# Attention and feed-forward in one kernel: scores in steps of four heads, exponentials over two PSUM banks instead of three

**Trace summary.** One profiled execution on the slowest core, in us unless ns is written; L12 is line 12 of the kernel. 1 busy time (PEld: TensorE's weight loads), 2 busy tenths in 40 slices (PEclk: granted clock), 3 DMA queues, 4 the chain that ended last, 5 costly groups with the idle time before them and its releaser, 6 DMA issues.

```text
span 627.6 us, 9368 instructions
## 1 busy us (share of the span) xinstructions
PE 533.6 (85%) x3584; PEld 165.8 (26%) x3584; DVE 248.8 (40%) x617; ACT 496.1 (79%) x373; POOL 29.3 (5%) x28
## 2 busy tenths in 40 slices
PE   0526719999999998999999998999899989998993
PEld 0322202333223322332223222323133212322231
DVE  3673115624563336523563337334441313131222
ACT  2114807988898988897898889898889999889982
POOL 1020002000110011000110011000200000000000
PEclk9965958999999998999999999999999999999997
DMA  7002240122002100301012100311021100000000
GB/s 204 2 25 101 101 175 2 55 84 80 1 33 103 64 22 1 128 33 60 1 48 89 68 18 13 122 48 39 0 94 59 68 2 2 1 17 1 1 2 18
DMA packets 26814, 31.12 MB, mean 50 GB/s; under 512 B 5392, under 2 KB 14480, under 8 KB 26768
## 3 DMA queue, kind: packets, MB, share of 16 engines
q1 hardware_dynamic: 25472, 29.38, 13.0%
q10 hardware_dynamic: 1296, 1.12, 0.6%
HBM read 3.22 MB, written 10.49 MB: 22 GB/s over the span
## 4 chain that ended last, share of the span: by engine, by line
PE 63%; ACT 12%; issue 11%; SPq 7%; DVE 4%; DMA 2%; DVEq 1%; POOL 0%; ACTq 0%
PE heads_o L480 29%; PE scores L466 16%; ACT probs L614 11%; PE misc L504 7%; SPq L304 3%; PE misc L511 3%; SPq L308 3%; PE misc L492 3%; PE misc L500 1%; PE misc L410 1%; DMA norm_w<-in_kn_w 1%; DMA qk_rows<-post_room 1%; PE scores L426 1%; DVE heads_t L821 1%; SPq L296 1%
## 5 line engine op out<-in xcount | busy, mean ns | idle before, releaser
L614 ACT ACTIVATE probs<-scores 128x1536 f32<-128x1536 f32 x342 | 473.0, 1457 | 86.0 <-PE scores L466 85.3
L480 PE MATMUL heads_o<-probs,v_all 128*9 128x512 f32 x2048 | 267.3, 602 | 17.0 <-DVE heads_t L821 16.7
L466 PE MATMUL scores<-q_stack,k_stack 32*128 32x512 f32 x1024 | 168.7, 498 | 33.8 <-ACT probs L614 23.5
L466 PEld LDWEIGHTS scores<-q_stack,k_stack 32*128 32x128 f32 x1024 | 63.6, 184 | 240.6 <-ACT probs L614 156.9
L480 PEld LDWEIGHTS heads_o<-probs,v_all 128*9 128x9 f32 x2048 | 32.6, 89 | 92.5 <-issue 72.0
L504 PE MATMUL misc<-xT,w_ffn 128*128 128x512 f32 x96 | 55.0, 655 | 1.7 <-DVE xT L778 1.3
L821 DVE STREAM_TRANSPOSE heads_t<-heads_o 128x512 f32<-128x512 f32 x32 | 23.0, 717 | 80.9 <-PE heads_o L480 61.3
L796 DVE SCALAR_TENSOR_TENSOR tanh_gate<-tanh_gate,gate 128x512 f32<-128x512 f32 x24 | 16.6, 693 | 62.5 <-PE misc L504 62.5
L793 DVE COPY gate<-misc 128x512 f32<-128x512 f32 x24 | 16.4, 683 | 52.2 <-PE misc L504 52.2
L511 PE MATMUL misc<-w_ffn,gate 128*128 128x128 f32 x192 | 29.9, 292 | 0.0
L511 PEld LDWEIGHTS misc<-w_ffn,gate 128*128 128x128 f32 x192 | 23.8, 190 | 21.9 <-issue 21.2
(11 more groups left out here) (88 smaller groups left out, 239.0 us busy)
## 6 DMA issues: line engine op xcount, KB each, us to landing
q_stack<-parts SPq DMA_DIRECT2D x112, 64.0 KB, 1.9
k_stack<-parts SPq DMA_DIRECT2D x112, 64.0 KB, 1.9
qk_rows<-parts SPq DMA_DIRECT2D x14, 512.0 KB, 3.4
x_all<-in_x SPq DMA_DIRECT2D x8, 256.0 KB, 5.6
out<-post_room SPq DMA_DIRECT2D x8, 256.0 KB, 2.3
k_stack<-post_room SPq DMA_DIRECT2D x16, 64.0 KB, 1.9
q_stack<-post_room SPq DMA_DIRECT2D x16, 64.0 KB, 1.9
qk_rows<-post_room SPq DMA_DIRECT2D x2, 512.0 KB, 4.9
```

Of the source, the lines that this page charges most:

```text
L466: last = nc.tensor.matmul(scores[:, g % 2, n % GROUP, :], k_stack[rows, i // 2 % 2, q, t * P:(t + 1) * P].bitcast(F32R), q_stack[rows, i % ...
L480: last = nc.tensor.matmul(heads_o[j * VW:j * VW + VC, :], v_all[:, i // 2 * KT + t, 4 * q + j, :], probs[:, g % PRING, pos, :], start=t == ...
L614: nc.scalar.activation(probs[:, g % PRING, 0:some, :], scores[:, g % 2, 0:some, :], ACT.Exp, scale=SCORE_SCALE).then_inc(probs_ready, 1)
```

**Starting point.**

- time, median of 3 runs: 631.54 us (631.09 to 632.98)
- the profiled execution's own time: 629.43 us
- its span in the profile: 627.6 us
- TensorE matmul busy: 533.6 us (85%)
- ScalarE busy: 496.1 us (79%)
- VectorE busy: 248.8 us (40%)
- exponentials (L614) busy, idle before: 473.0 us, 86.0 us
- value matmuls (L480) busy: 267.3 us
- score matmuls (L466) busy: 168.7 us
- mean granted clock of TensorE: 0.953

**Reference program.**

```python
def attention(x):                       # after the layer norm
    qkv = (x @ Wqkv.T + bqkv).reshape(B, S, 3, 16, 8)
    q, k, v = qkv[:, :, 0], qkv[:, :, 1], qkv[:, :, 2]
    q, k = rms_norm(q, qn_w), rms_norm(k, kn_w)
    scores = einsum('bhsd,bhtd->bhst', q, k) / sqrt(8)
    out = einsum('bhst,bhtd->bhsd', softmax(scores), v)
    return out.reshape(B, S, 128) @ Wproj.T + bproj

def ffn(x):                             # integer weights times 1/127
    return (silu(x @ w_gate.T) * (x @ w_up.T)) @ w_down.T

xn = layernorm(x)
out = x + attention(xn) * silu(ffn(xn))
```

**Patch.** The groups become two banks, in a ring of three places (again six PSUM banks), and TensorE does the scores of one whole step, four heads, into two places at a time, signalling after each pair. An exponential covers 1024 elements, and the ring of results has nine places of two banks. Before the scores of step n, TensorE waits until 2n - 1 exponentials are done. A slot is now a step instead of a group: the value matmuls come two slots behind the scores, the jobs hang on slots counted in steps, and in a slot whose value matmuls begin a quad the jobs come ahead of them.

```diff
-GROUP = 3
-GROUPS = -(-BANKS // GROUP)
-PRING = 6
+GROUP = 2
+GROUPS = BANKS // GROUP
+SRING = 3
+PRING = 9
...
-PREP_JOBS = [(1, "xT", 0), (8, "qkv", 0), (10, "qkv", 1), (12, "qkv", 2), (14, "qkv", 3), (24, "kT", 1), (26, "qT", 0)]
-FFN_JOBS = [(3, "gate", 0), (4, "gate", 1), (16, "gate", 2), (22, "up", 0), (28, "up", 1), (30, "up", 2)]
-DOWN_SLOTS = [32, 34, 36, 38]
-POST_SLOT = 6
-TANH_GATE_SLOT = 18
-TANH_Y_SLOT = 40
+PREP_JOBS = [(1, "xT", 0), (6, "qkv", 0), (7, "qkv", 1), (9, "qkv", 2), (10, "qkv", 3), (18, "kT", 1), (20, "qT", 0)]
+FFN_JOBS = [(2, "gate", 0), (3, "gate", 1), (12, "gate", 2), (16, "up", 0), (21, "up", 1), (22, "up", 2)]
+DOWN_SLOTS = [24, 26, 27, 28]
+POST_SLOT = 5
+TANH_GATE_SLOT = 14
+TANH_Y_SLOT = 30
+LAG = 2
...
 def slot_of_step(n):
-    return group_of(4 * n + 3) + 2 + (n % KT == 0)
+    return n + LAG
...
-            def score(g):
-                if g >= 2:
-                    pe.wait_ge(probs_ready, g - 1)
-                for n in banks_of(g):
...
+            def score(n):
+                if n > 0:
+                    pe.wait_ge(probs_ready, 2 * n - 1)
...
+                for j in range(4):
+                    g, at = place_of(4 * n + j)
                     rows = slice(32 * j, 32 * j + 32)
-                    last = nc.tensor.matmul(scores[:, g % 2, n % GROUP, :],
+                    last = nc.tensor.matmul(scores[:, g % SRING, at, :],
                                             k_stack[rows, i // 2 % 2, q, t * P:(t + 1) * P].bitcast(F32R),
                                             q_stack[rows, i % 2, q, :].bitcast(F32R), start=True, stop=True)
-                last.then_inc(scores_ready, 1)
+                    if at == GROUP - 1:
+                        last.then_inc(scores_ready, 1)
...
-            for g in range(ALL_SLOTS):
-                if g < GROUPS:
-                    score(g)
-                while n < ALL_STEPS and slot_of_step(n) <= g:
-                    weigh_v(n)
-                    n += 1
-                for name, u, arg in jobs.at(g):
+            for slot in range(ALL_SLOTS):
+                if slot < ALL_STEPS:
+                    score(slot)
+                i, k = divmod(slot, STEPS)
+                n = slot - LAG
+                if 0 <= n < ALL_STEPS and n % KT > 0:
+                    weigh_v(n)
+                for name, u, arg in jobs.at(slot):
                     if name != "down":
                         job(name, u, arg)
-                i, k = unit_slots(g)
                 if i < UNITS and k in DOWN_SLOTS:
                     down(i, DOWN_SLOTS.index(k))
+                if 0 <= n < ALL_STEPS and n % KT == 0:
+                    weigh_v(n)
...
-                    act.wait_ge(probs_used, (GROUP * (g - PRING) + GROUP - 1) // 4 + 1)
-                some = len(banks_of(g))
-                nc.scalar.activation(probs[:, g % PRING, 0:some, :], scores[:, g % 2, 0:some, :], ACT.Exp,
+                    act.wait_ge(probs_used, (g - PRING) // 2 + 1)
+                nc.scalar.activation(probs[:, g % PRING, :, :], scores[:, g % SRING, :, :], ACT.Exp,
                                      scale=SCORE_SCALE).then_inc(probs_ready, 1)
```

More of the change, by code:

```diff
@@ L44, with first_step, place_of @@
 EXPONENT = 0x7F800000
-PREP_JOBS = [(1, "xT", 0), (8, "qkv", 0), (10, "qkv", 1), (12, "qkv", 2), (14, "qkv", 3), (24, "kT", 1), (26, "qT", 0)]
-FFN_JOBS = [(3, "gate", 0), (4, "gate", 1), (16, "gate", 2), (22, "up", 0), (28, "up", 1), (30, "up", 2)]
-DOWN_SLOTS = [32, 34, 36, 38]
-POST_SLOT = 6
-RMS_SLOTS = {16: (0,), 17: (1, 2), 18: (3, 4)}
-TANH_GATE_SLOT = 18
-TANH_Y_SLOT = 40
[L54 to L67, removed]
+PREP_JOBS = [(1, "xT", 0), (6, "qkv", 0), (7, "qkv", 1), (9, "qkv", 2), (10, "qkv", 3), (18, "kT", 1), (20, "qT", 0)]
+FFN_JOBS = [(2, "gate", 0), (3, "gate", 1), (12, "gate", 2), (16, "up", 0), (21, "up", 1), (22, "up", 2)]
+DOWN_SLOTS = [24, 26, 27, 28]
+POST_SLOT = 5
+RMS_SLOTS = {12: (0,), 13: (1, 2), 14: (3, 4)}
+TANH_GATE_SLOT = 14
+TANH_Y_SLOT = 30
+NEXT_X_SLOT = 30
+STATS_SLOTS = {0: 15, 1: 23}
+LAG = 2
+def first_step(unit):
+    return STEPS * unit
+def place_of(bank):
+    return divmod(bank, GROUP)
 def slot_of_step(n):
-    return group_of(4 * n + 3) + 2 + (n % KT == 0)
+    return n + LAG
 def slot_of_heads(i, q):
@@ L84, in __init__ @@
         for i in range(UNITS):
-            at = first_group(i)
+            at = first_step(i)
             if i + 2 < UNITS:
@@ L89, in __init__ @@
             every += [(at + DOWN_SLOTS[-1], "down", i, 0)]
-        every += [(first_group(i + 1) + POST_SLOT, "proj", i, 0) for i in range(UNITS)]
+        every += [(first_step(i + 1) + POST_SLOT, "proj", i, 0) for i in range(UNITS)]
         every.sort()
@@ L114, in attention_ffn @@
         qk_rows = nc.dram_tensor("qk_rows", (UNITS, 2, 2, P, UNIT), F32, kind="Internal").ap()
-        scores = ctx.enter_context(nc.psum_tensor("scores", [P, 2, GROUP, 512], F32))
+        scores = ctx.enter_context(nc.psum_tensor("scores", [P, SRING, GROUP, 512], F32))
         heads_o = ctx.enter_context(nc.psum_tensor("heads_o", [P, UNIT], F32))
         misc = ctx.enter_context(nc.psum_tensor("misc", [P, 512], F32))
-        bank = [scores[:, n // GROUP, n % GROUP, :] for n in range(2 * GROUP)]
+        bank = [scores[:, n // GROUP, n % GROUP, :] for n in range(SRING * GROUP)]
         x_all = sb("x_all", [P, UNITS * T, D])
@@ L133, in attention_ffn @@
         bqkv_in = early[:, 3 * HIDDEN + 3 * D:3 * HIDDEN + 6 * D]
-        late = early[:, 2 * GROUP * UNIT:]
+        late = early[:, 3 * GROUP * UNIT:]
         ident = sb("ident", [P, P])
@@ L273, in attention_ffn @@
         block = ctx.enter_context(nc.Block())
[L275 to L280, removed]
+        ALL_SLOTS = ALL_STEPS + POST_SLOT + 1
         def general_path(engine, run):
@@ L339, in _ @@
                     if u >= 4:
-                        sp.wait_ge(scores_ready, group_of((u - 2) // 2 * 2 * STEPS * 4 - 1) + 1)
+                        sp.wait_ge(scores_ready, 2 * first_step((u - 2) // 2 * 2))
                     sp.wait_ge(k_split, i + 1)
@@ L346, in _ @@
                     keep(u, 0, ws, q_moved)
-                    sp.wait_ge(scores_ready, group_of((i + 1) * STEPS * 4 - 1) + 1)
+                    sp.wait_ge(scores_ready, 2 * first_step(i + 1))
                     for q in range(QUADS):
@@ L447, in _ @@
             pe.wait_ge(w_ready, 1)
-            def score(g):
-                if g >= 2:
-                    pe.wait_ge(probs_ready, g - 1)
-                for n in banks_of(g):
[L454 to L464, removed]
+            def score(n):
+                if n > 0:
+                    pe.wait_ge(probs_ready, 2 * n - 1)
+                i, q, t = n // STEPS, n // KT % QUADS, n % KT
+                if t == 0:
+                    if i < 2:
+                        pe.wait_ge(k_first[q], 2 * COMBOS * 16)
+                    if i == 0:
+                        pe.wait_ge(q_first[q], COMBOS * 16)
+                    elif q == 0 and i == 1:
+                        pe.wait_ge(q_second, QUADS * COMBOS * 16)
+                    elif q == 0:
+                        pe.wait_ge(k_moved, i // 2 * 2 * MOVED)
+                        pe.wait_ge(q_moved, (i - 1) * MOVED)
+                for j in range(4):
+                    g, at = place_of(4 * n + j)
                     rows = slice(32 * j, 32 * j + 32)
-                    last = nc.tensor.matmul(scores[:, g % 2, n % GROUP, :],
+                    last = nc.tensor.matmul(scores[:, g % SRING, at, :],
                                             k_stack[rows, i // 2 % 2, q, t * P:(t + 1) * P].bitcast(F32R),
                                             q_stack[rows, i % 2, q, :].bitcast(F32R), start=True, stop=True)
-                last.then_inc(scores_ready, 1)
+                    if at == GROUP - 1:
+                        last.then_inc(scores_ready, 1)
             def weigh_v(n):
@@ L476, in weigh_v @@
                     pe.wait_ge(o_free, n // KT)
-                pe.wait_ge(probs_ready, group_of(4 * n + 3) + 1)
+                pe.wait_ge(probs_ready, 2 * n + 2)
                 for j in range(4):
-                    g, pos = divmod(4 * n + j, GROUP)
+                    g, at = place_of(4 * n + j)
                     last = nc.tensor.matmul(heads_o[j * VW:j * VW + VC, :], v_all[:, i // 2 * KT + t, 4 * q + j, :],
-                                            probs[:, g % PRING, pos, :], start=t == 0, stop=t == KT - 1)
+                                            probs[:, g % PRING, at, :], start=t == 0, stop=t == KT - 1)
                 last.then_inc(probs_used, 1)
@@ L516, in _ @@
             pe.wait_ge(ffn_loaded, FFN_DMAS * 16)
-            n = 0
-            for g in range(ALL_SLOTS):
-                if g < GROUPS:
-                    score(g)
-                while n < ALL_STEPS and slot_of_step(n) <= g:
+            for slot in range(ALL_SLOTS):
[4 more added lines that the diff above has]
```

(27 more changed lines are left out.)

**After the run.** Run time went up by 2.2%.

| | before | after |
|---|---|---|
| median | 632.26 us (631.09 to 634.84, 4 runs) | 646.47 us (645.12 to 649.22, 4 runs) |
| ratio, 95% interval | | 1.0225 (1.0175 to 1.0275) |
| span of the profiled execution | 627.6 us | 643.6 us |
| exponentials: busy, idle before | 473.0 us, 86.0 us | 483.5 us, 91.8 us |
| score matmuls busy | 168.7 us | 132.9 us |

The kernel is 14 us slower. The 35.8 us taken from the score matmuls show up nowhere in the time; TensorE's busy time as a whole, in which overlapping matmuls count once, fell by 18.3 us.

The account below looks back on a forecast made before the run. The prediction took TensorE and ScalarE to be bound to each other in the loop over heads. With idle time about equal, 631.5 + 22 for the exponentials, less some 12 from slack, gave 641 us, range 615 to 657.

Parts of the forecast that it names:

- Four scores at a time: Score matmuls on TensorE: 256 fours instead of 342 threes take off some 35 us, less a fourth weight load each.
- The exponentials over two banks: ScalarE's exponentials of 1024 elements: about 0.97 us each, 512 of them near 495 us, 22 us more.
- TensorE may be late by 0.3 us only: Shorter buffer between scores and exponentials: TensorE's allowed delay falls to about 0.3 us, against some 0.7 before.
- 17 work steps: Steps per unit that carry jobs: they lose 5 to 6 us of ScalarE time, over eight units some 45.
- the balance: ScalarE's idle time in the loop stays about equal while the exponentials grow by 22 us, less some 12 recovered: 641 us.
- slack: TensorE's spare time in a four-head step, 1.45 us against ScalarE's 1.94, claimed to recover some 12 us.
- the prediction's own mechanism: In the loop over heads, gate matmuls make TensorE late past the shorter buffer, idling ScalarE 0.3 to 0.55 us each.

**Why the prediction was right, and where its reason was not.**

The forecast was 641 us (615 to 657), slower; measured were 646.5 us, 14 us over the kernel before. Direction and range held, but not for the reason given: two terms were off in opposite senses, and what made the kernel slower was not in the prediction. Point by point:

- Four scores at a time cost TensorE no more than three, so about 35 us of matmul time should go. Right: the score matmuls' busy time fell from 168.7 to 132.9 us.
- The exponentials over two banks should cost 22 us more. Measured were 10.5 (473.0 to 483.5 us), so this term was priced at twice its cost. The prediction took 0.97 us for each (its own figures, 1.059 less 0.07, make 0.99); measured were 483.5/512 = 0.944 us, since one lasts 1.041 us, not 1.059, and neighbours overlap by 0.10 us on the average.
- TensorE may be late by 0.3 us only, so a lone job leaves ScalarE idle for 0.3 us and one in a row of jobs for 0.55; over "17 work steps", of which the job list has 18, that is 5 to 6 us a unit. Right in kind and size: a lone gate job left 0.32 us, and with the xT job moved one slot earlier a unit idles 6.1 us (68.2 less 62.1 us busy), of which 1.0 us is a wait of TensorE for VectorE at the qkv projections.
- The step that failed is the balance: the loop idles about as much as before, less some 12 us for slack, so the time grows by the exponentials. In the changed kernel nothing was recovered; the idle time ahead of the exponentials grew from 86.0 to 91.8 us. With xT moved one slot earlier, which leaves little but what the prediction had described, it fell to 76.5 us, and the exponentials were busy 10.1 us longer: the two cancel, and that kernel took 629.9 us beside 631.7 for the kernel before. So the prediction's own mechanism, with the exponentials at their measured cost, makes a kernel about as fast as before. That it said "slower" and the result was slower is luck.

What made the kernel slower is a wait that the prediction didn't have. The new slots put VectorE's taking of a finished quad's heads ahead of its copy of xT (the transposed input of the gate matmuls) out of the one bank misc. The next gate matmul needs that bank and, TensorE's program being in order, holds up the value matmuls and scores behind it by 1.9 to 2.1 us in each of five units of 512 queries. With VectorE's order alone exchanged (copy first, then heads), all slots as in the change, the kernel took 628.2 us; with only the xT job moved one slot earlier, 629.9 us. Both are a little below the kernel before (631.7 us beside them), so 16 to 18 us hang on that order, more than the 14 us by which the change was slower. The change also moved the first gate job one slot nearer to xT; whether its old distance would have hidden the wait was not run, but in the one unit of the kernel before in which the heads came first, it waited 1.35 us at that distance.

The wait itself is worth 2.1 us in a unit where the clock stays at full speed (70.3 us against 68.2 with xT moved), some 10.5 us in all. The other 5 us between these two kernels lie in units in which TensorE's granted clock fell to half (1.2 GHz): in the loop from 100 us on this happened six times in the changed kernel and once before. In the changed kernel TensorE had each time stood idle shortly ahead of it, behind the wait for xT or while ScalarE did the tanh; units with one such stretch took 71.4 us, one with two 73.2. With xT moved two of the six remained. But with xT and the third qkv projection both moved one slot earlier there were again six, and that kernel took 628.8 us: the falls are not tied to the wait for xT alone, and the gain doesn't depend on them. What decides whether a fall comes stays open. An extra matmul put where TensorE waits for the tanh halved their number and took 3.3 us off, within the noise of the two intervals, so the price of a fall is read from the units and not shown by a run of its own.

The Trainium skill ("ScalarE: Activation LUTs", section "What ACT_TABLE_LOAD costs") gives an activation with immediate scale and bias 186 ns and 0.833 ns per element, and about 93 ns of overlap between neighbours. An estimate by that page is 512 x (186 + 853 - 93) ns = 484 us for the exponentials; the trace agrees, with 483.5 us busy. The Trainium skill ("TensorEngine Tiling (Array Packing)", section "PSUM Bottleneck") says that tiling speeds up TensorE but not the emptying of PSUM. The trace agrees: the scores took 35.8 us less, and the engines that empty PSUM gave nothing back, ScalarE at the scores (busy 10.5 us longer) and VectorE at misc (a wait of 2.1 us a unit).

**What to carry to other kernels.**

When work is hung on new slots, read for every shared buffer what the engine that empties it has in front of that piece in its own program, and not only how long the pieces are: here an order of two operations on an engine that was busy 39% was worth 16 to 18 us, more than the whole loss of 14 us. A row "engine A waits for engine B" that is new or has grown in the trace after is the place to look, even if it is only 9.7 us in 5 waits, since an in-order engine passes such a wait on to all that stands behind it. And the gain in the engine that feeds a two-sided loop, here 35.8 us of score matmuls, did not show in the time; that the short buffer between the two is the reason is argued from the 0.32 us that each lone job left idle, and no run altered the buffer alone.

**What was unexpected of the hardware.**

Half-speed stretches of TensorE's clock came in the middle of a loop in which it was busy about 89% (88.69 of 100 us), after single waits of 1.7 to 2.1 us; a lone wait like these did not always bring one (the unit from 284.9 to 355.2 us kept 1.00). Two kernels that differ in the place of one job, with the same wait of 1.72 us for the tanh in each unit, had six falls and two. Four score matmuls in four row bands held TensorE as long as three, 0.43 us.
